# The first experts' join rebuilt with scattered stores, and the second experts' pairs written out

## What was changed

Each block's output is now scattered by POOL to its pair's place in token order (eight blocks behind the gathers, in the same loop of issues), and SyncE loads the tiles back with eight plain transfers. The places come from one more small sort in PE and VectorE in front of the blocks. ScalarE's loop over the blocks is written out. The folding matmuls of the second attention's first step move between the last blocks, the turning of the keys to the end of the first attention. ScalarE normalises four of the eight tiles, and the first projection waits for half of the tokens. In the last layer the centring of tiles 0 to 6 is moved to later tiles, the inverse roots go to POOL as a power, the sort of the scales goes ahead of the first rows, and the 39 pairs are written out on three engines, with the words of the next group read after the fourth pair. Cut to its core:

```diff
-            link(dve.tensor_copy(R.y_index[:], pos))
...
+            dve.wait_ge(bconsts_built, 3)
+            for k in range(2):
+                ins = dve.tensor_tensor(slot_part[:, k], R.of_block[:, 0, k * NT:(k + 1) * NT],
+                                        slot_of[:, k:k + 1, :].to_broadcast([P, NT, NBLK]), ALU.mult)
+            ins.then_inc(slot_parts_ready, 1)
...
+            pe.wait_ge(slot_parts_ready, 1)
+            for c in range(n):
+                mm = pe.matmul(bank[7][:, 0:R.n_blk], R.at_row[:, c, :], slot_part[:, c // NT, c % NT, :], start=c == 0, stop=c == n - 1)
+            mm.then_inc(slot_summed, 1)
...
             for par in range(2):
-                sp.sem_inc(y_stored[par], 16)
-            with sp.Fori(0, NBLK // 2) as i:
-                for par in range(2):
-                    sp.wait_ge(y_copied, 2 * i + par + 2)
-                    sp.dma_start(y_rows[bass.ds((2 * i + par) * P, P), :], y[par][:]).then_inc(y_stored[par], 16)
+                sp.wait_ge(y_stored[par], 16 * (NBLK // 2))
+            y_by_tile = y_rows[0:2 * NT * P].rearrange("(k t p) d -> p k t d", k=2, p=P)
+            for c in range(NT // 2):
+                for k in range(2):
+                    sp.dma_start(yg[:, 2 * c:2 * c + 2, k, :], y_by_tile[:, k, 2 * c:2 * c + 2]).then_inc(y_back[c], 16)
...
             pool.wait_ge(owner_ready, 1)
-            for j in range(NBLK):
-                if j >= 4:
+            for j in range(NBLK + 8):
+                if 4 <= j < NBLK:
                     pool.wait_ge(xgT_ready, j - 2)
                     pool.wait_ge(gathered[j % 4], 16 * (j // 4))
-                pool.indirect_dma_start(out=xg[j % 4][:].bitcast(U32), out_offset=None, in_=x_rows,
-                                        in_offset=bass.IndirectOffsetOnAxis(ap=RB.owner[:, j:j + 1], axis=0)).then_inc(gathered[j % 4], 16)
-            for par in range(2):
-                pool.wait_ge(y_stored[par], 16 * (NBLK // 2) + 16)
-            for t in range(NT):
-                for k in range(2):
-                    c = k * NT + t
-                    pool.indirect_dma_start(out=yg[:, t, k, :], out_offset=None, in_=y_rows,
-                                            in_offset=bass.IndirectOffsetOnAxis(ap=RB.y_index[:, c:c + 1], axis=0)).then_inc(rows_back[t], 16)
+                if j < NBLK:
+                    pool.indirect_dma_start(out=xg[j % 4][:].bitcast(U32), out_offset=None, in_=x_rows,
+                                            in_offset=bass.IndirectOffsetOnAxis(ap=RB.owner[:, j:j + 1], axis=0)).then_inc(gathered[j % 4], 16)
+                if j == 8:
+                    pool.wait_ge(slot_ready, 1)
+                if j >= 8:
+                    b = j - 8
+                    pool.wait_ge(y_copied, b + 2)
+                    pool.indirect_dma_start(out=y_rows, out_offset=bass.IndirectOffsetOnAxis(ap=slot[:, b:b + 1], axis=0),
+                                            in_=y[b % 2][:], in_offset=None).then_inc(y_stored[b % 2], 16)
...
+            link(pool.memset(minus_half[:], -0.5))
             pool.memset(acc[:], 0.0).then_inc(acc_cleared, 1)
+            for batch, (lo, hi) in enumerate(((0, FIRST_ROWS), (FIRST_ROWS, NT))):
+                pool.wait_ge(var_ready, batch + 1)
+                pool.tensor_tensor(rstd[:, lo:hi], var[:, lo:hi], minus_half[:, lo:hi], ALU.pow).then_inc(root_ready, 1)
...
+            pe.wait_ge(kv_rotated, 1)
+            for t in range(NT):
+                mm = pe.transpose(bank[t // 4][:, (t % 4) * P:(t % 4 + 1) * P], kvr[:, t].rearrange("p a d -> p (a d)"), identf[:])
+            mm.then_inc(kv_turned, 1)
...
+            def fold_queries(u, q, par, banks):
+
+                pe.wait_ge(f_loaded[par], 32 * q + 32)
+                for c in range(2):
+                    if banks == A_BANKS:
+                        pe.wait_ge(s_less, 2 * u + 1 + c)
+                    for h in range(2):
+                        mm = pe.matmul(bank[banks[c]][:, h * QD:(h + 1) * QD], f_wq[par][:, h, c * P:(c + 1) * P],
+                                       f_kcq[par][:, h, :], start=True, stop=True)
+                    mm.then_inc(A_ready, 1)
...
+                if j == NBLK - 4:
+                    fold_queries(0, 0, 0, A_BANKS_0)
+                if j == NBLK - 3:
+                    pe.wait_ge(hid_done, NBLK + 1)
+                    fold_values(0, 0, V_BANK_0)
+                if j == NBLK - 2:
+                    fold_keys(0, 0)
...
-            pe.wait_ge(kv_rotated, 1)
             pe.wait_ge(y_copied, NBLK + 1)
-            for t in range(NT):
-                mm = pe.transpose(bank[4 + t // 4][:, (t % 4) * P:(t % 4 + 1) * P], kvr[:, t].rearrange("p a d -> p (a d)"), identf[:])
-            mm.then_inc(kv_turned, 1)
-            pe.wait_ge(kvrT_ready, 2)
...
+                    if isinstance(u, int) and u == 0 and n == 1:
+                        pe.wait_ge(XNT_split, NT // 2)
...
-            fold(0, 0, 0)
-            fold_keys(0, 0)
             pe.wait_ge(V_done, 1)
             pe.wait_ge(M_done, 1)
-            pe.wait_ge(XN_ready, 2)
+            pe.wait_ge(kvrT_ready, 2)
             for h in range(NT // 2):
+                if h == 0:
+                    pe.wait_ge(XN_ready, 2)
+                if h == NT // 4:
+                    pe.wait_ge(XN_acted, NT // 2)
                 for k in range(2):
                     for t in range(2):
                         mm = pe.transpose(bank[h][:, (2 * k + t) * P:(2 * k + t + 1) * P],
                                           XN[:, 2 * h + t, k * P:(k + 1) * P], identf[:])
                 mm.then_inc(XN_turned, 1)
-            pe.wait_ge(XNT_split, NT // 2)
+            pe.wait_ge(XNT_split, NT // 4)
             rotated(0, 0)
...
-            def pairs_d(i, n, ahead):
-                packs = [blocks_of(8 // PACK * i + g) for g in range(8 // PACK)]
-                for r in range(n):
-                    b = (packs[r // PACK] >> (B_BITS * (r % PACK))) & (NT - 1)
-                    j = 8 * i + r
-                    e = ((j + NE_D) - b) & (NE_D - 1)
-                    pe.wait_ge(pT_ready, j + 1)
-                    pe.wait_ge(z_added, j + 1)
-                    for k in range(2):
-                        mm = pe.matmul(bank[4 + r % 4][:, 0:H], pT_d[r % 4][:, k * P:(k + 1) * P],
-                                       WE_k[:, bass.ds(e, 1), k, :].rearrange("p a o -> p (a o)"), start=k == 0, stop=k == 1)
-                    mm.then_inc(z_ready, 1)
-                    if ahead and r + 2 < NT:
-                        turn_rows_d(r + 2)
-                    if ahead and r == 2:
-                        sort_scales()
+            def words_of(i):
+                return [blocks_of(8 // PACK * i + g) for g in range(8 // PACK)]
 
             pe.wait_ge(WE_ready, NE_D)
             pe.sem_inc(z_ready, 4)
+            sort_scales()
             turn_rows_d(0)
             turn_rows_d(1)
             pe.wait_ge(pairs_ready, 1)
-            pairs_d(0, 8, True)
-            with pe.Fori(1, NGROUP - 1) as i:
-                pairs_d(i, 8, False)
-            pairs_d(NGROUP - 1, NPAIR_D - 8 * (NGROUP - 1), False)
+            ahead = words_of(0)
+            for j in range(NPAIR_D):
+                i, r = divmod(j, 8)
+                if r == 0:
+                    words = ahead
+                b = (words[r // PACK] >> (B_BITS * (r % PACK))) & (NT - 1)
+                e = ((j + NE_D) - b) & (NE_D - 1)
+                pe.wait_ge(pT_ready, j + 1)
+                pe.wait_ge(z_added, j + 1)
+                for k in range(2):
+                    mm = pe.matmul(bank[4 + r % 4][:, 0:H], pT_d[r % 4][:, k * P:(k + 1) * P],
+                                   WE_k[:, bass.ds(e, 1), k, :].rearrange("p a o -> p (a o)"), start=k == 0, stop=k == 1)
+                mm.then_inc(z_ready, 1)
+                if j + 2 < NT:
+                    turn_rows_d(j + 2)
+                if r == 3 and i + 1 < NGROUP:
+                    ahead = words_of(i + 1)
...
                 act.wait_ge(y_ready, j + 1)
-                act.wait_ge(y_stored[par], 16 * h + 16)
+                if h:
+                    act.wait_ge(y_stored[par], 16 * h)
                 act.activation(y[par][:], bank[6][:, 0:H], ACT.Copy, scale=hs[r][:, 5:6]).then_inc(y_copied, 1)
...
-            with act.Fori(0, NBLK // 4 - 1) as i:
+            for i in range(NBLK // 4 - 1):
...
+            act.wait_ge(scales_q_ready, 1)
+            for t in range(NT // 2, NT):
+                act.activation(XN[:, t, :], X[:, t, :], ACT.Identity, scale=rstd[:, t:t + 1], bias=less_mean_q[:, t:t + 1]).then_inc(XN_acted, 1)
...
+            dve.wait_ge(slot_summed, 1)
+            dve.tensor_scalar(slot_f[:, 0, :], bank[7][:, 0:NBLK], 0.0, cst[:, C_ROW:C_ROW + 1], ALU.is_ge, ALU.mult)
+            link(dve.tensor_tensor(slot_f[:, 1, :], spare[:], bank[7][:, 0:NBLK], ALU.add))
```

(135 more changed lines are left out.)

86 lines of the change are left out of this document (32 added, 54 removed).

## The program it belongs to

```python
x = x + _L0_xattn_ref(_layernorm(x), ctx_512, ctx_512)
x = x + _L0_ffn_ref(_layernorm(x), router_w, gate_w, up_w, down_w)      # 8 experts, 2 for each token
x = x + _L1_xattn_ref(_layernorm(x), ctx_512, Wq, w_kc_q, w_kc_kv, W_qr, W_kr, Wo)
x = x + _L1_ffn_ref(_layernorm(x), weight, scale, expert_masks, router_w)  # 32 experts, 1 for each token

def _L0_ffn_ref(...):
    probs = jax.nn.softmax(x @ router_w.T, axis=-1)
    top_w, top_i = jax.lax.top_k(probs, 2)
    top_w = top_w / jnp.sum(top_w, axis=-1, keepdims=True)
    ...
    for e in range(E):
        out = out + combine[:, e:e + 1] * expert_ffn(x, gate_w[e], up_w[e], down_w[e])

def _L1_ffn_ref(...):
    top1_w, top1_idx = jnp.max(probs, axis=-1), jnp.argmax(probs, axis=-1)
    ...
        y = jnp.einsum('bsi,oi->bso', x, w_scaled * mask_e)
        out = jnp.where((top1_idx == e_idx)[..., None], y * top1_w[..., None], out)
```

## Where the time went without the edit

| what | us |
|---|---|
| median of three runs | 575.08 |
| the profiled execution | 574.46 |
| its span from the first to the last instruction | 572.6 |
| busy: PE / VectorE / ScalarE / POOL | 409.3 / 387.6 / 226.1 / 111.4 |
| the first blocks' loop, first hidden product to last output copied | 143.5 to 229.8 |
| the sixteen gathers back, first issue to last landing | 232.4 to 254.4 |
| second attention's first projection | 267.0 |
| the second experts: first gather of sorted rows | 502.7 |
| first pair, ninth pair on PE | 509.6, 527.9 |
| last pair's matmuls end | 558.2 |

### One profiled run, no edit

How to read it: one execution, slowest core, us unless ns; L and a number is a source line. 1 busy time by engine, 2 the same in 40 slices (tenths; PEclk the granted TensorE clock), 3 DMA queues, 4 the chain that set the end, 5 groups by cost and what they waited for, 6 DMA issues and landing times.

```text
span 572.6 us, 11213 instructions
## 1 busy us (share of the span) xinstructions
PE 409.3 (71%) x3604; PEld 281.9 (49%) x3611; DVE 387.6 (68%) x947; ACT 226.1 (39%) x470; POOL 111.4 (19%) x113
## 2 busy tenths in 40 slices
PE   2637767342666665506999999999999999556881
PEld 1425556341333333305567575675756678534651
DVE  5999999955989996455485857657575737743443
ACT  3758989241678885201113123131231311233330
POOL 1080000004222300540000000490000086050014
PEclk9987977765788886655999999999999999858997
DMA  8935630511122211234042240420000532150001
GB/s 302 403 151 185 259 141 3 143 37 24 32 64 57 55 46 45 79 98 136 0 128 69 59 127 0 126 69 2 0 0 1 181 133 93 56 147 2 0 11 64
DMA packets 18515, 50.53 MB, mean 88 GB/s; under 512 B 2376, under 2 KB 7632, under 8 KB 17456
## 3 DMA queue, kind: packets, MB, share of 16 engines
q1 hardware_dynamic: 15920, 43.24, 21.9%
q0 software_dynamic: 2560, 6.83, 4.8%
HBM read 43.25 MB, written 6.82 MB: 87 GB/s over the span
## 4 chain that ended last, share of the span: by engine, by line
PE 46%; DVE 35%; issue 8%; POOL 4%; DMA 2%; ACT 2%; DVEq 1%; ACTq 0%; SPq 0%; POOLq 0%
PE bank L794 12%; PE bank L989 6%; PE bank L803 5%; PE bank L889 4%; PE bank L809 4%; DVE mx L1282 3%; DVE hid L1443 3%; DVE hs L1445 3%; DVE hid L1442 3%; PE bank L850 3%; POOL yg L523 3%; DVE raw L1321 3%; PE bank L778 2%; PE bank L830 2%; PE bank L840 1%
## 5 line engine op out<-in xcount | busy, mean ns | idle before, releaser
L1488 DVE TENSOR_TENSOR roped<-bank,cst 128x512 f32<-128x512 f32 x96 | 61.8, 686 | 48.0 <-PE bank L794 46.6
L536 POOL TENSOR_TENSOR WE<-WE,wT 128x512 f32<-128x512 f32 x32 | 40.5, 1302 | 187.6 <-DMA WE<-_L_ffn_expert_masks_dram 113.7
L516 POOL DMA_INDIRECT xg<-x_rows,owner_b x24 | 23.0, 958 | 139.3 <-DVE owner_b L375 94.5
L794 PE MATMUL bank<-XNT_hi,AW_hi 128*128 128x512 f32 x96 | 42.1, 438 | 1.7 <-DVE XNT_lo L1517 1.4
L1151 ACT ACTIVATE prob<-prob 128x512 f32<-128x512 f32 x16 | 10.0, 632 | 76.3 <-DVE prob L1497 76.3
L794 PE MATMUL bank<-XNT_lo,AW_hi 128*128 128x512 f32 x96 | 38.4, 400 | 0.0
L794 PE MATMUL bank<-XNT_hi,AW_lo 128*128 128x512 f32 x96 | 38.4, 399 | 0.0
L719 PE MATMUL bank<-ident,hid_q 128*128 128x128 bf16 x96 | 11.1, 250 | 28.0 <-DVE hid_q L1454 25.4
L803 PE MATMUL bank<-roped,MW 128*64 128x512 f32 x128 | 31.0, 605 | 0.1
L711 PE MATMUL bank<-W,xgT 128*128 x90 | 29.0, 451 | 2.5 <-ACT xgT L1091 1.1
L889 PE MATMUL bank<-VW,ctxT 128*128 128x256 f32 x128 | 30.8, 386 | 0.0
(11 more groups left out here) (277 smaller groups left out, 975.0 us busy)
## 6 DMA issues: line engine op xcount, KB each, us to landing
raw<-in_L_ffn_w_dram SPq DMA_DIRECT2D x8, 1536.0 KB, 6.8
f_all<-in_L_xattn_fold_dram SPq DMA_DIRECT2D x8, 768.0 KB, 5.1
kv<-in_keys_values_dram SPq DMA_DIRECT2D x8, 656.0 KB, 7.7
WE<-_L_ffn_expert_masks_dram SPq DMA_DIRECT2D x5, 768.0 KB, 7.5
y_rows<-y SPq DMA_DIRECT2D x24, 128.0 KB, 2.1
WE<-_L_ffn_expert_masks_dram SPq DMA_DIRECT2D x3, 1024.0 KB, 8.6
x_tok<-pay SPq DMA_DIRECT2D x8, 256.0 KB, 2.0
f_rot<-in_L_xattn_rot_dram SPq DMA_DIRECT2D x8, 224.0 KB, 6.9
```

The source lines that it names most:

```text
L516: pool.indirect_dma_start(out=xg[j % 4][:].bitcast(U32), out_offset=None, in_=x_rows, in_offset=bass.IndirectOffsetOnAxis(ap=RB.owner[:, j ...
L536: pool.tensor_tensor(WE[:, e], WE[:, e], wT[:], ALU.mult).then_inc(WE_ready, 1)
L794: mm = pe.matmul(bank[g][:], a[:, k, c * P:(c + 1) * P], b[:, k, g * 512:(g + 1) * 512], start=k == 0 and i == 0, stop=k == 1 and i == 2)
L1488: ins = dve.tensor_tensor(roped[n][:, r, :].rearrange("p (b s) -> p b s", s=S), src, cst[:, None, at:at + S].to_broadcast([P, 8, S]), ALU. ...
```

## Forecast, written ahead of the run

Short steps of one engine were taken to hold the others in the join of the first experts and the tail from the output projection on. 575.1 less 5 (join) and 11 (tail) gave 559 us, range 551 to 569.

## Measured

Run time went down by 3.2%.

The kernel after takes 557.03 us (median of four runs, 555.76 to 558.06) against 574.63 us (four runs, 573.8 to 575.5) for the kernel before, run beside it. The ratio is 0.9684 with a 95% interval of 0.9657 to 0.971, so about 17.6 us less; 559 us had been forecast, with 551 to 569 as the range. The profiled execution took 558.01 us, its span is 555.8 us. Busy times are PE 405.9, VectorE 382.6, ScalarE 228.3 and POOL 124.0 us: POOL works 12.6 us more than before, the others change by less than 1.5%. In the kernel before, the last pair's matmuls end at 560.80 us, not at the 558.2 of the table of times before. The gain is in when things start.

A forecast was written before the change was run, and what follows sets the result against it.

The forecast's parts named there:

- The gathers in a row: Join: sixteen POOL gathers behind the last block give way to eight plain loads, VectorE's eight tiles (about 12.3 us) then bound.
- POOL in the loop: Blocks of the first experts: two POOL transfers of 1.25 us fit in a block of 3.3 us, set by VectorE.
- The contrary case: Blocks: scatters late or crowding POOL, 4.2 us a block, 22 us lost, 581 us; chance of slower 0.05.
- Folding between the blocks: Last blocks: folding matmuls (2.9, 1.0 and 1.6 us) hold up the blocks' matmuls, last output 4 us later, at 234.
- The slot computation in front of the first block: Ahead of the first experts' blocks: costs 1.3 us, leaving 5 of the join's 6 us gain.
- Early scales: Tail, first eight pairs: root and sort early end VectorE's wait; 1.4 us a pair, paced by gathers and copies, 7 us gained.
- Centring: Tail, early tiles: centring costs up to 1.46 us beside POOL's products; deferring it gives about 1.3 us.
- Boundaries: Tail, between groups of pairs: PE idle 1.7 us; word loads remain, branch goes, about 0.8 us at each of four, 3 us.

## Review

### Why the prediction was right, and where its terms were off

The forecast was 559 us, 16 us less, from 5 us in the join of the first experts and 11 us in the last layer. Measured were 557.03 us and 17.6 us. The main cause is that two serial stretches became shorter. In the join, sixteen indirect transfers in a row no longer stand behind the last block, and from the last output to the second attention's first projection it is 27.9 us instead of 37.7. In the last layer, late scales, centring between the tiles and the turns of a loop no longer hold PE, and from the first tile to the last scatter it is 86.3 us instead of 95.6. The two are additive: with the new join alone the kernel gained 7.85 us, with the new last layer alone 10.3 us.

**The gathers in a row were the join's limit: right.** The forecast had sixteen POOL transfers behind the last block replaced by eight plain loads, with VectorE's adds and statistics as the new limit. With the old stores and the sixteen gathers put back alone the kernel took 562.66 us, 5.6 us more, and VectorE waited about 1.1 us a tile for a gather. In the changed kernel the steps behind the last output fell close to the forecast, counted from the start of its copy: the loads go out behind the store after 3.2 us (3 forecast), first add at 6.7 us (6), 13.1 us of adds and statistics (12.5), and 27.9 us in all to the projection (27). Not all of the 9.8 us saved there are the gathers': 2.9 lie behind the last statistic (11.0 us before, 8.1 after), and the kernel with the sixteen gathers put back has these 8.1 us too. They come with ScalarE's half of the normalising and the start on half of the tokens, which no run separates.

**POOL in the loop: right.** POOL issues a gather (0.97 us) and a scatter (1.0 us) in each block of about 3.3 us, and the blocks keep that pace: from the fifth to the twenty-first output it is 3.35 us a block, 3.36 before. The contrary case, crowding of POOL at 4.2 us a block, did not come about.

**Folding between the blocks: mis-sized.** The forecast let the last output slip by 4 us, from the folding matmuls' durations at their old place. Put back behind the blocks alone, they gave back 1.9 us in the blocks. Over all eight traces, from the first hidden product to the last output it is 86.97 to 88.68 us in the five kernels that fold between the blocks and 84.92 to 85.83 in the three that do not, 2.6 us apart in the mean. The first of the folding matmuls took 1.47 us between the blocks, where the granted clock was 1.00, and 2.92 us at the old place. PE has room in the blocks (from 150 to 215 us it is busy for 43.0 of 65 us, VectorE for 59.1), so most of it hid. Only the last one, 2.57 us from 226.84 on, held the turning (transposing) of a block for long: that block's quantised rows were ready at 225.97 and were turned at 229.34, and the last two outputs lie 4.86 us apart, instead of 2.55 in the kernel before.

The slot computation in front of the first block was to cost 1.3 us; it cost 0.6. From the sort's result to the first hidden product the five kernels with it take 9.36 to 9.40 us, the kernel before 8.72, and the one with the sixteen gathers put back, which has no slots, 8.78. (The new last layer alone, without slots too, took 9.46, but there the first gathered rows were turned 0.7 us later.) With both terms smaller, the join gave 7.3 us by its first projection, not 5. Up to the first tile of the last layer another 0.9 us come (202.6 us from the projection before, 202.1 with the new last layer alone, and 201.3 to 201.7 in the six kernels that start on half of the tokens); their cause was not separated.

**Early scales: right in kind, too large.** The first eight pairs were to lose their wait for VectorE's first add and run at 1.4 us, which would save 7 us, and 0.8 us more with the boundary behind them. They take 13.76 us up to the ninth, 1.72 each, instead of 18.36: 4.6 us saved. With the new join and the old last layer the stretch took 17.07 us, with the scales early and the pairs back in loops 14.80. So by these traces the early scales give 2.3 of the 4.6 us and writing out with reading ahead 1.0. The other 1.3 us go with the granted clock: in the kernel before it fell again to 0.59 (519.4 to 522 us) after PE had been busy for 0.73 of 3.40 us, and with the new join alone it was 1.00 behind the same wait. Nor did VectorE wait for the scales alone: in the kernel before they stood ready at 516.21, and most of the 2.0 us up to its first add at 518.23 went into reading the group's two words.

The pace is not set by gathers, as the forecast had it: no idle time of PE behind the first pair is put down to one. At first PE sets it: the first pair takes 2.07 us and the turning of the next rows 0.64, at a granted clock of 0.54 from 499 to 504 us, and PE is busy throughout. Before that it had been busy for 2.36 of 9 us at a grant of 0.50. From 504 to 513 us, at 1.00, PE is idle for 2.0 of 9 us: 0.85 where the words are read, 0.62 for ScalarE's copy, and 0.54 for which the profile shows no release. From the ninth pair on a pair takes 1.00 us in the mean at a grant of 1.00.

**Centring: more than forecast.** Only the excess of a slowed centring was credited, 1.3 us; the first to the eighth tile take 21.26 us instead of 23.80, 2.5 less. With the new join and the old last layer it was 23.82 us. Not the excess but the whole centring of a tile stood between one tile's add and the next: the first five tiles came at 2.4 to 3.1 us each, and now the fifth comes 8.33 us after the first instead of 10.51. PE was busy for 8.80 of those 10.51 us and is busy for all of the 8.33, so its output projection is the limit now. The other 0.4 us fits the root: before, its eleven small steps on VectorE (0.17 us each, 491.02 to 493.20) stood right ahead of the eighth tile's add at 493.31. The slowing itself is plain in the kernel before: a centring of 128x256 took 1.35 and 1.46 us beside POOL's products and 0.35 us behind them. The first deferred one still took 1.35 us, beside POOL's clearing of a buffer. The Trainium skill, page "SBUF — State Buffer", section "Who interferes with whom", says that VectorE and GpSimd (POOL) share a port pair, and that between GpSimd and a VectorE operation in a two-port mode whichever issues first has the pair for its whole instruction; the 1.46 against 0.35 us agrees, beside POOL products of 1.3 us each.

**Boundaries: right.** Forecast were 0.8 us at each of four. From the ninth to the thirty-third pair, which holds three boundaries, the written-out pairs take 23.99 us and the loop of the kernel before 26.46: 0.8 us each. With the pairs put back into loops the three take 26.75 us, and written out with the words read at the group's head, as in the loop, 24.12: 0.9 us each for the loop. The forecast's 1.7 us of idle PE was one boundary's; the four show 1.38, 1.70, 1.68 and 1.19. The reading ahead has no part in this: with the words read at the group's head the gaps were 0.85 to 0.94 us, against 0.74 to 0.90. The Trainium skill, page "Advanced Engine Details and Errata", section "Control Flow Timing", puts a compare-and-branch at about 108 ns; the measured 0.8 us is several times that, so more goes with a loop's turn here than the branch itself. What, no run separates: the loop also computes its wait values from its counter.

The closeness of the sum owes something to chance: the join with the way behind it gave 8.1 us by the traces instead of 5, the last layer 9.3 instead of 11. In the last layer the centring gave 1.2 us more than forecast and the first pairs about 3 us less; from the eighth tile to the first pair (16.24 and 16.36 us) and from the thirty-third pair to the last scatter (10.76 and 10.93) nothing was gained.

### What to carry to other kernels

Serial indirect transfers behind a loop are better spread inside it where the issuing engine has slack: here 24 scatters of 1 us vanished into blocks of 3.3 us, and sixteen gathers behind the loop cost 5.6 us. Cost work that is moved by the granted clock and the slack of its new place, not by its old duration: the same folding matmuls took 2.92 us in one place and 1.47 in the other, and yet the kernel was not slower with them at the old place, under the transfers. Reading a word earlier on an engine that works in order only moved the gap here (0.85 to 0.94 us at the head, 0.74 to 0.90 in the middle), except ahead of the first wait; writing the loop out shortened each boundary by 0.9 us. When a stretch becomes shorter, look for its next limit: with the centring gone from between the tiles, PE was busy in all of the 8.33 us.

### What was not expected of the hardware

VectorE's last add stands behind a wait in all kernels but the one before. It is longest in the two that have the new join and the pairs in a loop (2.87 and 3.22 us, put down to a remote event), although the last pair's matmuls had ended 4.2 and 4.1 us before that add; POOL is then idle for 1.6 us instead of 0.3 before the last scatter. Two written-out kernels show the same wait, shorter and without harm to the scatter: 1.85 us with the words read at the head and 1.52 with the sixteen gathers put back. In the other three, the kernel after among them, it is 0.71 to 0.76 us, and the row names PE. Its cause was not found.

POOL's power operation on 128x5 values takes 1.21 us, against 2.2 us for the eleven steps on VectorE that it replaces.
